# Attention and mixture-of-experts block: the projection of v put behind the first tile's prefix sums

### Which function is being tuned?

```python
# x1 = x + layernorm(attn(layernorm(x)));  out = x1 + layernorm(moe(layernorm(x1)))
q = softplus(to_z(x @ Wq.T + bq))
k = softplus(to_z(x @ Wk.T + bk))
v = to_z(x @ Wv.T + bv)
kv = jnp.cumsum(k[:, :, :, None] * v[:, :, None, :], axis=1)
k1 = jnp.cumsum(k, axis=1)
num = jnp.einsum('zsD,zsDe->zse', q, kv)
den = jnp.sum(q * k1, axis=-1, keepdims=True)
out = num / den        # then heads are joined, and @ Wo.T + bo
```

### What was edited?

On TensorE, the four matmuls of the v projection of stage F are issued after `prefix(at, 0)` of stage M instead of before it. The q and k projections stay ahead of both. The matmuls, their operands, their semaphores and all other engines' programs stay as they are.

```diff
@@ -649,11 +649,12 @@
                         m = pe.matmul(qk_ps[:, k * S:(k + 1) * S], w_qkv[:, k * D:(k + 1) * D], xnT[:],
                                       start=True, stop=True)
                     m.then_inc(qk_mm, 1)
+                prefix(at, 0)
+                if F:
                     for c in range(NT):
                         m = pe.matmul(xv_ps[:, c * D:(c + 1) * D], xnT[:, c * P:(c + 1) * P], w_qkv[:, 2 * D:3 * D],
                                       start=True, stop=True)
                     m.then_inc(v_mm, 1)
-                prefix(at, 0)
                 prefix(at, 1)
                 prefix(at, 2)
                 if R:
```

### What did one profiled run look like?

How to read it: one execution, slowest core, us unless ns; L and a number is a source line. 1 busy time by engine, 2 the same in 40 slices (tenths; PEclk the granted TensorE clock), 3 DMA queues, 4 the chain that set the end, 5 groups by cost and what they waited for, 6 DMA issues and landing times.

```text
span 736.5 us, 16200 instructions
## 1 busy us (share of the span) xinstructions
PE 563.4 (76%) x3734; PEld 447.4 (61%) x3735; DVE 535.6 (73%) x1794; ACT 442.7 (60%) x1373; POOL 448.0 (61%) x354
## 2 busy tenths in 40 slices
PE   2488888888888888888753099999999999994000
PEld 1255555555555555555443099999999999994000
DVE  2698999989899999899953555555565555552898
ACT  4786668777578777665232155555555555552775
POOL 0455556878878888788856536666666666664000
PEclk9699999999999999999965589999999999998555
DMA  9100111112222112211221322222222222212774
GB/s 349 35 16 0 44 44 54 52 41 74 71 63 65 42 48 72 72 51 52 65 67 62 111 74 83 70 76 83 65 72 77 65 78 81 72 57 76 239 240 147
DMA packets 53025, 59.02 MB, mean 80 GB/s; under 512 B 7388, under 2 KB 42337, under 8 KB 52736
## 3 DMA queue, kind: packets, MB, share of 16 engines
q1 hardware_dynamic: 44352, 41.60, 18.5%
q0 software_dynamic: 8640, 17.06, 7.2%
HBM read 31.98 MB, written 23.37 MB: 75 GB/s over the span
## 4 chain that ended last, share of the span: by engine, by line
PE 35%; DVE 8%; issue 3%; ACT 2%; DMA 2%; POOL 2%; DVEq 1%; SPq 0%; POOLq 0%; ACTq 0%
PE small L756 8%; PE out_ps L756 8%; PE kv_ps L744 2%; PE kv_ps L745 2%; PE kv_ps L746 2%; PE qk_ps L744 2%; PE qk_ps L745 2%; PE qk_ps L746 2%; POOL bucket L1148 1%; DVE rows L1103 1%; PE st_ps L733 1%; PE xv_ps L733 1%; PE st_ps L682 1%; DVE xn L1077 1%; DVE f_relu L1084 1%
## 5 line engine op out<-in xcount | busy, mean ns | idle before, releaser
L1179 POOL DMA_INDIRECT ychoice<-f_abs,dest x142 | 158.1, 1113 | 98.5 <-issue 72.7
L1137 POOL TENSOR_TENSOR kv<-qk,vx 128x1024 f32<-128x1024 f32 x64 | 127.1, 1988 | 58.5 <-PE kv_ps L633 42.6
L1148 POOL DMA_INDIRECT bucket<-rows,slot x128 | 125.6, 982 | 42.4 <-issue 41.6
L633 PE MATMUL kv_ps<-kv,par 128*128 128x512 f32 x256 | 125.9, 615 | 1.6 <-DVE o L937 1.6
L861 DVE TENSOR_REDUCE num<-prod 128x144 f32<-128x1152 f32 (+1 forms) x64 | 93.2, 1456 | 0.5
L826 DVE TENSOR_TENSOR prod<-kv_ps,qk 128x512 f32<-128x512 f32 x128 | 83.6, 681 | 10.8 <-PE kv_ps L633 10.5
L756 PE MATMUL out_ps<-W,f_exp 128*128 x576 | 70.0, 274 | 0.0
L756 PE MATMUL small<-W,f_ln 128*128 x560 | 68.1, 274 | 0.0
L756 PEld LDWEIGHTS out_ps<-W,f_exp 128*128 128x128 f32 x576 | 67.3, 191 | 0.0
L633 PEld LDWEIGHTS kv_ps<-kv,par 128*128 128x128 f32 x256 | 45.7, 197 | 34.5 <-issue 34.5
L756 PEld LDWEIGHTS small<-W,f_ln 128*128 128x128 f32 x560 | 65.5, 191 | 0.0
(11 more groups left out here) (186 smaller groups left out, 1426.8 us busy)
## 6 DMA issues: line engine op xcount, KB each, us to landing
xe<-bucket SPq DMA_DIRECT2D x36, 132.0 KB
xn<-bucket SPq DMA_DIRECT2D x35, 132.0 KB, 2.2
xe<-in_x SPq DMA_DIRECT2D x16, 256.0 KB, 3.7
xr<-in_x SPq DMA_DIRECT2D x16, 256.0 KB, 3.3
x_all<-x SPq DMA_DIRECT2D x16, 256.0 KB, 2.5
qkT<-ychoice SPq DMA_DIRECT2D x16, 256.0 KB, 2.9
out<-rows SPq DMA_DIRECT2D x16, 256.0 KB, 2.4
W<-in_wexp SPq DMA_DIRECT2D x1, 2584.0 KB, 10.9
```

Source lines behind the costliest of these rows:

```text
L633: pe.matmul(kv_ps[k][:], tri_s, kv[c % 2][:, k * 512:(k + 1) * 512], start=True, stop=True).then_inc(cum, 1)
L1137: gp.tensor_tensor(kv[c % 2][:].rearrange("p (h e d) -> p h e d", h=H, d=DH), qk[p][:, c, D:2 * D].rearrange("p (h d) -> p h d", h=H)[:, : ...
L1148: gp.indirect_dma_start(out=bucket, out_offset=bass.IndirectOffsetOnAxis(ap=slot[p][:, n:n + 1], axis=0), in_=rows[p][:, n // 2, :], in_of ...
L1179: gp.indirect_dma_start(out=ychoice, out_offset=bass.IndirectOffsetOnAxis(ap=dest[q][:, k:k + 1], axis=0), in_=yv[q][:, k, :], in_offset=N ...
```

### How fast was the old version?

| | us |
|---|---|
| median of 3 runs | 742.73 (740.22 to 744.1) |
| the profiled execution, its own time | 738.57 |
| span of the profiled execution | 736.5 |
| TensorE busy (matmul) | 563.4 (76%) |
| VectorE busy | 535.6 (73%) |
| ScalarE busy | 442.7 (60%) |
| GpSimd busy | 448.0 (61%) |

### Faster or slower?

Faster: a run takes 2.7% less time than it did.

The changed kernel takes 723.48 us (median of 4 executions, 720.74 to 723.74); the kernel before took 743.41 us beside it (median of 4, 740.22 to 744.29). The ratio is 0.9731 with a 95% interval of 0.9693 to 0.9769, 19.9 us less. The profiled execution took 720.74 us, its span is 718.8 us. The prediction was 730.5 us (726 to 737).

The account below looks back on a forecast made before the run. Layer 1 was taken as bound by a loop between TensorE and VectorE; 15 steps times 0.87 us is 13 us, giving 729.7 us, set to 730.5 us for VectorE's thin slack, range 726 to 737 us (8 chances in 10).

Parts of the forecast that it names:

- The loop between TensorE and VectorE: Layer 1: this loop bounds it; VectorE idles nearly only at step heads, 13.8 us in 13 steps, with v inside that wait.
- v hidden in the wait for the masked state, nothing given back: Behind the first tile, v fills TensorE's 0.53 us idle time; second tile's matmuls start about 0.85 us earlier, 0.87 us a step.
- VectorE's slack suffices, ScalarE and the division don't wait: At the next head VectorE's 1.00 us idle exceeds the 0.89 gained; v is ready near 205, ScalarE reads it at 207.00.
- the slower way, 748 us: First sums held by VectorE's division of the batch before; v adds 0.36 us in 15 steps, 5.4 us; slower: chance 0.04.
- Fifteen steps: Layer 1: fifteen steps have a batch at both stages, each gaining 0.87 us, 13 us in all.

### Why the time fell by more than predicted

The main cause of the measured outcome is two gains of about the same size. The moved v matmuls leave the path, 0.89 us in each of twelve steps, 10.7 us. And stretches in which TensorE's clock fell from 2.4 to 1.2 GHz, at 1.64 us a piece, nearly vanish. They get about 9 us, the rest of the 19.9. The two profiled executions show 5.0 us of it directly, in three long steps that are gone; the size of the whole rests on runs with two or four extra matmuls a step, whose results nobody uses, in one of TensorE's waits: these took 8.4 to 11.0 us off the kernel before. The second gain was not in the prediction at all.

**The loop between TensorE and VectorE: right.** The prediction had each step open with VectorE waiting for TensorE's first prefix sum, and v inside this wait. In the part of layer 1 that was read that wait fell from 13.8 us in 13 steps to 1.8 us in two. Three of the 13 lasted 1.9 us each and stood right behind a long step, so about 4 us of the 13.8 were clock and not v. With only one of four v matmuls in front, the ordinary step fell from 21.40 to 20.74 us, all of the 0.66 us taken away.

**v hidden in the wait for the masked state, nothing given back: right for the step, off at one point within it.** It said 0.87 us a step. The ordinary step fell from 21.40 to 20.51 us. The second tile's matmul that needs the masked state came 0.70 us earlier in the step, not the 0.85 us that were said, since v, 0.89 us long, is longer than the wait of 0.53 us that it fills; with one of the four v matmuls in this place it came 0.89 us earlier. The third tile's came the full 0.90 us earlier, behind a wait of 0.84 us as before, so this cost nothing. Taking three quarters of v away behind the first tile moved the step by 0.01 us. With v one matmul earlier, ahead of the state matmul, the step was 21.05 us, since the state then waits for v.

**VectorE's slack suffices, ScalarE and the division don't wait: right.** In the changed kernel VectorE stands idle ahead of its first product in five of the steps that were read, 0.26 to 0.45 us in four and 1.50 us in one early step, and in the others not at all, so its slack there is nearly used up. ScalarE copied v at 196.56 us, right behind its softplus functions, with the v matmuls over by 194.53. TensorE's wait for the division stayed a single one of 1.8 us, so the slower way, 748 us, didn't open.

**Fifteen steps: too many.** "Fifteen steps have a batch at both stages. 15 times 0.87 us is 13 us." The step lengths show the gain in steps 4 to 15, twelve of them. Step 3 has both stages and lasts 18.65 and 18.66 us; VectorE had no wait at its head even before. What sets its length was not looked into. Step 2 varies from one kernel to another (17.33 to 18.71 us). In the last step TensorE reaches its late wait 0.90 us earlier, but from the opening of that step to the end both profiles take 407 us. Twelve times 0.89 is 10.7 us. With this term alone put right the forecast would have been 732 us, further from the measured 723.48 and not nearer.

**The clock: the step that failed.** The prediction's sum has no term for TensorE's clock: it put what the change does to it at nothing, without a reason. The profile of before had three steps of 23.04, 23.34 and 23.04 us among those of 21.40, and a granted clock of 0.93 in each, 1.00 in the others. Its executions, 736.4 to 746.5 us in 19 of them, spread over ten us, and the spans of the slow ones go with a lower mean clock: 734.8 us at 0.908, 744.5 at 0.898. What showed that this loss is real and can be had apart from the path: the kernel before with two useless matmuls of 0.22 us added in TensorE's late wait (for the third tile's masked state, near the end of a step) took 733.18 us beside 744.14, four took 734.24 beside 742.62, both with steps of 21.40 us and no long one. That is 8.4 to 11.0 us with the path unchanged. By 1.64 us a stretch it would be five to seven stretches in an execution, an estimate: the profiled execution of before, at 738.57 us one of its faster ones, shows three. From there to the changed kernel's 723.48 us it is 9.7 to 10.8 us, the 10.7 of the path. And the changed kernel with three such matmuls took 722.03 us: it had nearly none of the loss left, within the spread of its executions.

The page "TensorE: Matmul & The Clock Gate" of the Trainium skill (Part 1, What's actually happening) says that the default state is throttled and that activity releases the throttle. The traces agree at the start of layer 1: in the kernel before the clock fell to 0.50 in the first stretch without matmuls (22 to 26 us) and was back by 38 us, with TensorE busy from 34 us on. It also fell in the midst of three steps in which TensorE was busy 87% of the time (20.10 of 23.04 us in one) and idle for no more than 1.25 us at a stretch.

**What stays open** is by which part the move keeps the clock up. Two waits of TensorE in a step got shorter. The late one is 1.01 to 1.25 us in the kernel before and 0.77 to 1.20 us in the changed one; the early one, of 0.53 us ahead of the second tile, is gone. Filling the early wait alone gave 740.11 us beside 742.28, no measurable gain; lengthening the late one in the changed kernel by about 0.3 us gave 722.86 us, no loss, though two long steps were in its profile. So neither is shown to be the cause by itself. Nor does a long late wait suffice: nine of the twelve steps of before had it and kept the full clock. The shorter step may be the cause. The kernel before with one of four v matmuls in front, with a step of 20.74 us and waits as before, had one long step and gained 7.7 us beyond its path; the one with v ahead of the state matmul, with a step of 21.05 us, had four and gained only 2.2 us beyond it. That was not isolated.

### What carries over to other kernels?

Work that nobody needs soon belongs behind the work on which another engine waits, in a place where its own engine waits anyway; check that place to the single instruction, as standing one matmul earlier cost 0.54 us a step here. List the lengths of the steps of a loop before summing: a few long ones among equal ones are a cost of their own, and the granted clock of those windows says whether it is TensorE's clock. If it is, try a cheap filler in the wait just ahead of the drop: here two extra matmuls of 0.22 us in a step took 11 us off 744, though as much filler in an earlier wait gained nothing measurable.

### What did the runs show that was not expected?

- TensorE's clock fell to half, for 3.4 us in the stretch read above, though no wait of TensorE in the steps of the kernel before was longer than 1.25 us and it was busy 86% of an ordinary step. One such stretch lengthened a step by 1.64 us.
- Idle time of equal amount is not equal: with 2.49 us of it in a step, the kernel with two extra matmuls in the late wait had no long step and took 733.18 us, the one with them in the early wait had two and took 740.11 us.
- How much the executions spread differs from kernel to kernel: with steps of 21.05 us (v ahead of the state matmul) ten executions lay between 735.26 and 737.9 us, with four long steps in the profiled one, while 19 executions of before, with steps of 21.40 us, lay between 736.4 and 746.5 us.
